# Split TensorE passes reordered into high and remainder groups, and ScalarE's high columns made in two operations

## The edit

In half A the high passes of chunks 1 and 2 wait for ScalarE's columns alone, and the low passes follow behind the wait for VectorE's remainder. In half B all six high passes come first, then the three low passes, the last two behind the wait for the accumulating DMA. ScalarE makes `high` in two operations: columns 0 to 1056 (or 1232), which VectorE's remainder needs, and the columns up to 1408, which the DMA needs. The second one comes first in even sets; for odd sets it stands one ReLU of half B earlier than before. VectorE makes its own high columns of an odd set before the remainder of the set ahead of it. GpSimd puts its gathers ahead of `set_columns`.

```diff
         def split(s):
             return s - WHOLE + 1
+        def by_act(s):
+            return slice(0, by_dve(s)), slice(by_dve(s), SPLIT - CHUNK)
...
                 pool.wait_ge(end_copied[s % SPLIT_RING], 16 * split_uses(s))
                 pool.wait_ge(end_high_made, split(s))
-                pool.wait_ge(high_made, split(s))
+                pool.wait_ge(middle_high_made, split(s))
                 nc.gpsimd.dma_start(out=low[:, s % SPLIT_RING, by_dve(s):SPLIT].bitcast(fp32),
...
                 end_remainder(s)
-                if (s + 2) % BSETS == 0 and s + 2 < SETS:
-                    set_columns((s + 2) // BSETS)
                 for ahead in (2 * s + 4, 2 * s + 5) if 2 * s + 5 <= s + AHEAD else (s + AHEAD,):
...
                         gather_set(ahead, gathered[n % EMB_SEMS])
+                if (s + 2) % BSETS == 0 and s + 2 < SETS:
+                    set_columns((s + 2) // BSETS)
...
                         dve.wait_ge(low_made, split(s - X_RING))
+                        dve.wait_ge(middle_high_made, split(s - X_RING))
...
                 if e + 3 < SETS:
                     product(e + 3)
+                    end_high(e + 3)
                 if e + 2 < SETS:
                     remainder(e + 2)
                 if t == 0 and T >= 1:
                     softmax_scale(T - 1)
-                if e + 3 < SETS:
-                    end_high(e + 3)
...
-                nc.scalar.activation(high[:, s % SPLIT_RING, 0:BY_ACT], x[:, s % X_RING, PLAIN:PLAIN + BY_ACT],
+                part = by_act(s)[0]
+                nc.scalar.activation(high[:, s % SPLIT_RING, part], x[:, s % X_RING, PLAIN + part.start:PLAIN + part.stop],
                                      ACT.Copy, scale=-1.0).then_inc(high_made, 1)
+            def make_middle_high(s):
+                act.wait_ge(product_ready, formed(s))
+                if s >= SPLIT_RING + WHOLE:
+                    act.wait_ge(main_done, 2 * (s - SPLIT_RING) + 2)
+                part = by_act(s)[1]
+                nc.scalar.activation(high[:, s % SPLIT_RING, part], x[:, s % X_RING, PLAIN + part.start:PLAIN + part.stop],
+                                     ACT.Copy, scale=-1.0).then_inc(middle_high_made, 1)
...
                 if 0 < e < SETS - 2:
+                    make_middle_high(e + 2)
                     make_high(e + 2)
...
+                if e == 0:
+                    make_middle_high(2)
+                    make_high(2)
                 relu("A", e + 1)
-                if e == 0:
-                    make_high(2)
+                if e + 3 < SETS:
+                    make_middle_high(e + 3)
...
-            def passes(s, c, to):
-                cols = slice(CHUNK * c - PLAIN, CHUNK * (c + 1) - PLAIN)
-                h, l = high[:, s % SPLIT_RING, cols], low[:, s % SPLIT_RING, cols]
+            def high_passes(s, c, to):
+                h = high[:, s % SPLIT_RING, CHUNK * c - PLAIN:CHUNK * (c + 1) - PLAIN]
                 nc.tensor.matmul(to, minus_w_high[:, :], h, start=True, stop=False)
                 nc.tensor.matmul(to, minus_w_low[:, :], h, start=False, stop=False)
+
+            def low_pass(s, c, to):
+                l = low[:, s % SPLIT_RING, CHUNK * c - PLAIN:CHUNK * (c + 1) - PLAIN]
                 return nc.tensor.matmul(to, attn_w_high[:, :], l, start=False, stop=True)
...
                 if s >= WHOLE:
+                    pe.wait_ge(high_made, split(s))
+                    for c in range(1, 3):
+                        high_passes(s, c, main_psum[:, at + c, 0:CHUNK])
                     pe.wait_ge(low_made, split(s))
                     for c in range(1, 3):
-                        last = passes(s, c, main_psum[:, at + c, 0:CHUNK])
+                        last = low_pass(s, c, main_psum[:, at + c, 0:CHUNK])
...
                 for c in range(3):
                     if c == 1:
+                        pe.wait_ge(middle_high_made, split(s))
+                        pe.wait_ge(end_high_made, split(s))
+                    high_passes(s, 3 + c, main_psum[:, at + c, 0:CHUNK])
+                for c in range(3):
+                    if c == 1:
                         pe.wait_ge(end_made[s % SPLIT_RING], 16 * split_uses(s))
-                    last = passes(s, 3 + c, main_psum[:, at + c, 0:CHUNK])
+                    last = low_pass(s, 3 + c, main_psum[:, at + c, 0:CHUNK])
                 last.then_inc(main_done, 1)
```

More of the change, by code:

```diff
@@ L43, in dlrm_tower_kernel @@
     SPLIT = 2 * HALF - PLAIN
-    BY_ACT = SPLIT - CHUNK
     X_RING, SPLIT_RING, FM_RING = 3, 3, 3
@@ L135, in dlrm_tower_kernel @@
         low_made = sem("low_made")
+        middle_high_made = sem("middle_high_made")
         end_high_made = sem("end_high_made")
@@ L415, in end_high @@
                 dve.wait_ge(product_ready, formed(s))
-                nc.vector.tensor_scalar(high[:, s % SPLIT_RING, BY_ACT:SPLIT], x[:, s % X_RING, PLAIN + BY_ACT:2 * HALF],
+                nc.vector.tensor_scalar(high[:, s % SPLIT_RING, SPLIT - CHUNK:SPLIT], x[:, s % X_RING, 2 * HALF - CHUNK:2 * HALF],
                                         -1.0, None, ALU.mult).then_inc(end_high_made, 1)
```

## The computation

```python
# B, F, D, A = 1024, 33, 128, 128; e: (B, F, D), rows gathered from 33 tables
row, col = np.triu_indices(33, k=1)                 # 528 pairs
inner = e[:, row] * e[:, col]                       # (B, 528, 128)
fm = relu(einsum('bpd,ad->bpa', inner, attn_W) + attn_b)
scores = einsum('ba,bpa->bp', gnn, fm)
attn = softmax(scores, axis=1)
z = concatenate([gnn, einsum('bp,bpd->bd', attn, inner) * 100.0, gnn], axis=1)
h = maximum(z @ W_top1 + b_top1, 0)                 # 384 -> 512
h = maximum(h @ W_top2 + b_top2, 0)                 # 512 -> 256
y = h @ W_top3                                      # 256 -> 1
```

## Baseline

| what | value |
|---|---|
| time, median of 3 runs | 1209.66 us (1209.4 to 1213.44) |
| the profiled execution's own time | 1209.88 us |
| its span | 1208.1 us |
| PE (matmul) busy | 1189.6 us, 98% |
| DVE (VectorE) busy | 1122.0 us, 93% |
| ACT (ScalarE) busy | 987.1 us, 82% |
| POOL (GpSimd) busy | 822.7 us, 68% |
| granted TensorE clock | 1.0 |
| chain that ended last | PE 74%, DMA 7%, issue 6%, POOL 5%, ACT 4%, DVE 3% |

### One profiled run, no edit

How to read it: one execution, slowest core, us unless ns; L and a number is a source line. 1 busy time by engine, 2 the same in 40 slices (tenths; PEclk the granted TensorE clock), 3 DMA queues, 4 the chain that set the end, 5 groups by cost and what they waited for, 6 DMA issues and landing times.

```text
span 1208.1 us, 24664 instructions
## 1 busy us (share of the span) xinstructions
PE 1189.6 (98%) x9378; PEld 946.1 (78%) x9378; DVE 1122.0 (93%) x952; ACT 987.1 (82%) x1049; POOL 822.7 (68%) x654
## 2 busy tenths in 40 slices
PE   8999999999999999999999999999999999999999
PEld 6777777787788887887777887787877877788866
DVE  6899999999999999999999999999999999999953
ACT  5888898888888888788878889788888888888864
POOL 8877868676687675877668776877767677577300
PEclk9999999999999999999999999999999999999999
DMA  4667576565765667565666566665576565766520
GB/s 110 167 159 166 136 173 158 141 143 144 167 159 140 138 163 167 135 149 142 157 161 147 131 146 172 148 149 139 137 179 148 135 145 144 172 147 144 135 46 1
DMA packets 114350, 173.26 MB, mean 143 GB/s; under 512 B 43701, under 2 KB 44474, under 8 KB 114234
## 3 DMA queue, kind: packets, MB, share of 16 engines
q0 software_dynamic: 45024, 91.59, 40.0%
q1 hardware_dynamic: 69066, 80.11, 19.7%
q10 hardware_dynamic: 144, 0.00, 0.0%
HBM read 19.34 MB, written 0.00 MB: 16 GB/s over the span
## 4 chain that ended last, share of the span: by engine, by line
PE 74%; DMA 7%; issue 6%; POOL 5%; ACT 4%; DVE 3%; SPq 0%; DVEq 0%; POOLq 0%; ACTq 0%
PE main_psum L687 15%; PE scores_psum L739 15%; PE main_psum L689 13%; PE main_psum L688 13%; PE main_psum L697 10%; DMA low<-high 6%; PE main_psum L755 4%; POOL emb L304 3%; PE main_psum L836 2%; ACT high L565 2%; PE main_psum L769 2%; DVE x L409 2%; POOL low L335 1%; DMA low<-x 1%; ACT fm L557 1%
## 5 line engine op out<-in xcount | busy, mean ns | idle before, releaser
L557 ACT ACTIVATE fm<-main_psum,attn_bias 128x1056 f32<-128x1056 f32 x512 | 583.6, 1140 | 181.2 <-PE main_psum L689 178.9
L409 DVE TENSOR_TENSOR x<-fields 128x2112 f32<-128x2112 f32 (+1 forms) x257 | 601.2, 2340 | 2.2 <-ACT fields L581 1.9
L304 POOL DMA_INDIRECT emb<-table,index x256 | 516.8, 2019 | 67.9 <-issue 58.7
L687 PE MATMUL main_psum<-high,minus_w_high 128*128 128x352 f32 x1270 | 495.1, 390 | 12.7 <-DMA low<-high 8.9
L335 POOL DMA_DIRECT2D low<-high x254 | 238.8, 940 | 265.3 <-ACT high L565 205.6
L689 PE MATMUL main_psum<-low,attn_w_high 128*128 128x352 f32 x1270 | 412.3, 325 | 0.0
L688 PE MATMUL main_psum<-high,minus_w_low 128*128 128x352 f32 x1270 | 411.7, 324 | 0.0
L423 DVE TENSOR_TENSOR low<-x,high 128x1232 fp32r<-128x1232 f32 (+1 forms) x254 | 354.0, 1394 | 30.8 <-ACT high L565 27.2
L565 ACT ACTIVATE high<-x 128x1408 fp32r<-128x1408 f32 x254 | 349.9, 1377 | 2.4 <-DVE x L409 2.4
L687 PEld LDWEIGHTS main_psum<-high,minus_w_high 128*128 128x128 f32 x1270 | 239.5, 189 | 105.8 <-issue 29.3
L688 PEld LDWEIGHTS main_psum<-high,minus_w_low 128*128 128x128 f32 x1270 | 239.6, 189 | 26.2
(11 more groups left out here) (69 smaller groups left out, 365.1 us busy)
## 6 DMA issues: line engine op xcount, KB each, us to landing
low<-x SPq DMA_DIRECT2D x192, 264.0 KB
low<-high POOLq DMA_DIRECT2D x192, 264.0 KB
low<-x SPq DMA_DIRECT2D x62, 352.0 KB
low<-high POOLq DMA_DIRECT2D x62, 352.0 KB
emb<-table,index POOLq DMA_INDIRECT x256, 2.6
diag<-normed_t SPq DMA_DIRECT2D x112, 33.0 KB
w<-w_top SPq DMA_DIRECT2D x3, 256.0 KB, 3.8
gnn<-gnn_t SPq DMA_DIRECT2D x1, 512.0 KB, 3.5
```

What stands on the lines that cost most here:

```text
L304: nc.gpsimd.indirect_dma_start(out=emb[:, n % EMB_RING, v, :], out_offset=None, in_=table, in_offset=bass.IndirectOffsetOnAxis(ap=index[:, ...
L409: nc.vector.tensor_tensor(to.rearrange("p (g k i) -> p g k i", g=rows, k=SHIFTS), left, right, ALU.mult).then_inc(product_ready, 1)
L557: nc.scalar.activation(fm[:, s % FM_RING, HALF * part:HALF * (part + 1)].rearrange("p (c n) -> p c n", c=3), main_psum[:, at:at + 3, 0:CHU ...
L687: nc.tensor.matmul(to, minus_w_high[:, :], h, start=True, stop=False)
```

## A guess before measuring

TensorE's rate was taken to bind, with stalls for the accumulating DMA recoverable: 1209.66 us less 6.7 recovered plus 1 for the extra ScalarE operation gave 1204.0 us, range 1197 to 1211.

## On the chip

Faster: a run takes 0.5% less time than it did.

The changed kernel takes 1203.35 us, median of nine runs (1201.92 to 1207.85), against 1209.72 us for the kernel before (1209.19 to 1213.44). The ratio is 0.995, with a 95% interval of 0.9935 to 0.9964: faster by about 6 us.

What follows compares the result with a forecast made beforehand.

Steps and rivals of the forecast that it cites:

- TensorE's rate binds outside stalls: Undisturbed stretches: two blocks of four sets lie 17.84 us apart with only TensorE between; sixty-four blocks make 1142 of 1209.66 us.
- The stall for the accumulating DMA is what can be won, 9 to 16 us: TensorE's waits for that DMA: 8.9 us of idle matmul time or 16.0 us of idle weight-load time are recoverable.
- Six to seven of them are recovered: Of the 9 to 16 us stall at TensorE, earlier DMA issue and later low passes recover 6 to 7 us.
- The DMA is issued two to three microseconds earlier for odd sets: GpSimd's accumulating DMA: ScalarE's separate operation before the second half's ReLU lets odd sets issue it two to three microseconds earlier.
- The extra ScalarE operation costs about 1 us net: ScalarE: one more operation per set, about 0.14 us fixed, some 35 us over 254 sets; idle gaps leave about 1 us.
- strongest way to a slower kernel: ScalarE blocks on VectorE's late product, holding the next ReLU and a PSUM slot: about 1235 us; slower by over 0.5%: 0.11.
- VectorE's new order is absorbed by the later low pass: VectorE's reordered high columns delay a remainder by a third of a microsecond, which TensorE's later low pass absorbs.
- The third of a microsecond: VectorE: the delay of a remainder by the reordered high columns, claimed as a third of a microsecond.

## Afterwards

### Why the prediction came out right, and where its steps failed

The forecast was 1204.0 us, in a range of 1197 to 1211; measured were 1203.35 us. The main cause of the gain is TensorE's order of passes, which alone took the kernel to 1202.62 us from 1209.95. That the other parts sum to about nothing is luck: VectorE's order cost some 6 us, and the early small ScalarE operation won 4 to 5 back. Point by point:

- **TensorE's rate binds outside stalls: right.** The period of four sets was 17.84 us before and 17.86 us after, with nearly equal matmul busy time (1189.6 and 1188.0 us).
- **The stall for the accumulating DMA is what can be won, 9 to 16 us: right.** With TensorE never waiting for that DMA, all else as before, the kernel took 1197.51 us against 1209.95, so the stall, with what followed from it, cost 12.4 us.
- **Six to seven of them are recovered: right in sum, and the main cause is TensorE's order.** The low passes moved behind the high ones, so that in half B the wait for the DMA comes four passes later. With this alone the kernel took 1202.62 us against 1209.95 (ratio 0.9937, interval 0.9921 to 0.9953), the whole gain. Everything else of the change without it took 1210.35 us: no gain. The weight loads' 25 waits for the DMA before came to 16.0 us, 0.64 us each on average, which is what four passes of 0.16 us cover; waits longer than that (the longest was 1.7 us) are only shortened. The same run also moved half A's wait for VectorE's remainder; the two halves were not timed apart.
- **The DMA is issued two to three microseconds earlier for odd sets: wrong in size.** It was issued 1.1 us earlier (4.0 instead of 5.1 us behind the product, medians of the odd sets). The step that failed is taking the one wait that the profile names, GpSimd's 205.6 us for ScalarE, as all that held the DMA. Another stood just behind it: the plain copy into the same columns. GpSimd waited 260.3 us for that copy in the changed kernel. In one set the high columns were ready at 689.53 us and GpSimd was free at 690.26, but the DMA was issued at 691.32 us, when the copy issued at 687.57 had landed. Without TensorE's order all other parts, VectorE's costly order among them, took 1210.35 us against 1209.95, although the DMA was issued early there too.
- **The extra ScalarE operation costs about 1 us net: right in kind.** ScalarE was busy 21 us longer, where some 35 us were estimated, and with TensorE's order and the split together the kernel took 1200.54 us, no more than with the order alone. The forecast's strongest way to a slower kernel, a ScalarE that blocks on a late product and holds the ReLUs, did not come: over all sets, the small operation waited 2.8 us for products.
- **VectorE's new order is absorbed by the later low pass: wrong.** Added to TensorE's order alone, it took the kernel from a ratio of 0.9937 to 0.9985 (1206.52 us against 1207.76), some 6 us given back. GpSimd's new order, added alone, cost nothing (ratio 0.9927). The third of a microsecond by which the forecast had the high columns delay a remainder is right: with VectorE's order added, the remainder of even sets starts 4.77 us behind its product instead of 4.43 (medians). The step that failed is that TensorE's later low pass absorbs this. Between TensorE's order with VectorE's (1206.52 us) and with GpSimd's (1199.79 us), TensorE's matmul idle rose from 9.6 to 13.1 us, in waits for ReLUs, for the DMA and for the remainder. By which path the late remainder lengthens the first two was not shown.

Two errors cancelled. The early placement of ScalarE's small operation did help beside the other parts: the whole change took 1203.35 us, and with the small operation not early 1207.92 us. Whether it would help without VectorE's order was not run. TensorE's order won 7.3 us, VectorE's order gave back nearly as much, and the early operation made up for most of that. The forecast had taken the gain as shared by order and early DMA, and VectorE's part as nothing, and arrived at about the same sum. The changed kernel is no faster than TensorE's order with GpSimd's (ratio 0.995 against 0.9927).

"DMA: Bandwidth & Descriptors" of the Trainium skill, section "Anatomy of one DMA", gives a transfer issued by GpSimd a fixed cost of about 2.0 us plus its bytes at 436 GB/s; for 264 KB (270,336 bytes) that makes an estimate of 2.6 us. The changed kernel's profile has a median of 3.5 us from issue to landing for the accumulating DMAs of this size whose landing it shows; gathers and copies ran beside them. The two differ, and the measurement decides. The copy ahead of the accumulation takes time in series with it: in no set of the changed kernel did GpSimd issue the accumulating DMA sooner than 2.57 us behind the issue of its copy.

### What to carry to other kernels

Where a matmul accumulates over several operands in PSUM, take the passes whose operand comes late last, across all banks of the group: here that gave 7.3 us, with nothing else changed. Before making one input of a DMA or an operation earlier, ask which of its other inputs comes next, because the profile names only one, and check that name against the times: here it once named columns that had been ready for 4.4 us. When a change has several parts, time them one by one: here one part won everything, and another part took nearly as much back.

### What the runs showed of the hardware that was not expected

The order of VectorE's instructions at 93% load moved the whole kernel by about 6 us, while VectorE's idle over the span changed from 79.3 to 81.0 us. A second ScalarE operation of 176 or 352 columns took 384 ns on average, against the 1195 ns of the one of 1232 or 1056 columns: together 1579 ns, 202 ns more than the single one of 1408 columns (1377 ns). As busy time this made only 21 us over 254 sets, since neighbouring operations overlap in the records: one small operation ran from 675.72 to 676.09 us, and the large one behind it began at 675.96.

When ScalarE's operation was the last that GpSimd waited for, the accumulating DMA was issued 0.59 us behind its end (kernel before, median of 103 waits). When the plain copy was, it was issued 0.29 us behind the copy's landing (changed kernel, median).

A stretch of granted clock 0.5 (1.2 GHz) cost little at the very start and more a few microseconds later. With VectorE's order, 6.8 us of it from 22.3 us on left the end of the twelfth ReLU at 42.9 us; with GpSimd's order added, 6.8 us of it from 30.8 us on put that end at 45.5 us. TensorE had been busy 12.9 of the 15 us from 15 to 30 us before the later one. Behind either stretch the clock was 1.0 (2.4 GHz). These are single executions.
